# First loads on Pool's queue in a new order, first V tiles together, and the weight means sent through DRAM

## The chip, the cores and the metric

The kernel runs on the 8 cores of one Trainium2 chip. Each core computes 1024 of the 8192 rows, with no exchange between cores. The metric is the device time of the slowest core, in microseconds, as the median of several runs.

## The reference

One layer on x of 8192 rows by 2048 columns:

```python
xn = layernorm(x)
q, k, v = heads(xn @ Wq.T), heads(xn @ Wk.T), heads(xn @ Wv.T)     # 16 heads of 128
s = 30 * tanh((q @ k.T / sqrt(128)) / 30)
s = where((j <= i) & (i - j < 1024), s, min)
attn = softmax(s) @ v @ Wo.T
alpha = mean(|W|, axis=1)                                          # one mean per row of W (2048 x 2048)
ffn = xn @ (where(W >= 0, 1, -1) * alpha).T + bias
y = x + attn * silu(ffn)
```

## The kernel before

A core gets its 1024 own rows and the 1024 rows ahead of them, 16 x tiles of 128 rows. `x_row(t)` maps tile t to rows, own rows first: t = 0 to 7 are the own rows, 8 to 15 the rows ahead. The program is written out by hand for each engine, with semaphores; each engine does its instructions in the order written.

**The opening.** SP's queue loads x tile t into one of six buffers (`NXB`, L173); tile t of 6 and more waits until tile t - 6 has been normalised. VectorE takes the statistics (L549 to L554). Pool computes the reciprocal root (L230), minus the mean times it (L232), and the normalised bf16 tile `xn_tm` (L237). TensorE transposes it in 16 pieces against an identity (L327), ScalarE copies the two halves into `xn_fm` (L483). With xn_fm in place, TensorE makes the projections of two heads at a time, a "group" of 20 tiles of 512 columns. Tile T is counted through the whole program: group g is T = 20g to 20g + 19. A V tile (L345, 32 products) needs two x tiles, a K tile (L335, 16 products) or Q tile (L354) four. In group 0, `block0` gives the order: V, V, K, K for the first 512 own rows (T = 0 to 3), the same for the other 512 (T = 4 to 7), four Q tiles (T = 8 to 11), then V, V, K, K twice for the rows ahead. `follow0(T)` says which x tiles are transposed after tile T: 2 and 3 after T = 0, then one a tile, T + 3. A V tile waits for the evictions of its rows (`xev`). A K or Q tile has no such wait, since earlier ones in the same order cover it. pr_ps has two banks, so tile T waits for the eviction of T - 2 (`bank_free`); in group 0 ScalarE evicts.

TensorE starts with 40 products on a buffer of zeros, and 16 and 4 more around the first two x tiles (`idle_run`, L310). Weights come on Pool's queue (L221), fp32 in DRAM and bf16 in the core, five tiles in a ring: Wv is issued once x0 has landed, Wk after x1 is normalised, Wq after x7, group 1's Wk and Wv after x12 and x14.

**Groups 1 to 7.** TensorE alternates a projection tile of group g with a piece of attention of group g - 1 (`attention`). VectorE evicts (L621 to L628). SP loads the rows of the FFN weight `wfr` in 32 pieces (`nat_load`), VectorE sums their magnitudes (L567) into `asum`, row 128b + p of W in partition p, column b. SP also moves attention's output with transposing DMAs (L194), one for each of 32 steps U.

**The FFN stage.** Four blocks ob of 512 output columns, each with nine slots: first a tile for the means (`T_ffn(ob, 0)`): VectorE makes four diagonal matrices from asum (L572), TensorE multiplies them with `meanm`, all 1/2048 (L449), so that each partition holds the block's 512 means; VectorE copies them to `alpha_b` (L657). Then eight FFN tiles (L457) with the signs of the weights, each multiplied with alpha_b by VectorE (L671), the bias added by Pool (L278), tanh by ScalarE (L531), `gate` by VectorE (L649). The attention of group 7 goes on beside them for the first 20 slots. After that come 32 tiles of the output projection (L470), each with two VectorE instructions and a store.

Of the kernel before, what the change touches and what calls it, by code (L numbers as in the profile page):

```python
# [38 lines left out]
def build_nc():
# [129 lines left out]
    def prog_sync(e):  # L169
        for t in range(16):  # L170
            if t >= NXB:
                e.wait_ge(S["xn_done"], t - NXB + 1)
# [130 lines left out]
    def prog_tensor(e):  # L303

        idle = q_fm[0][:, 0, 0:512]
        e.wait_ge(S["idle_set"], 1)

        def idle_run(n):
            for _ in range(n):
                e.matmul(o_ps[:, 0:2].rearrange("p a b -> p (a b)"), idle[:, 0:128], idle, start=True, stop=True)  # L310
# [439 lines left out]
```

## Time and profile before

| | us |
|---|---|
| median of 3 runs | 964.37 |
| lowest and highest | 962.49, 1105.06 |
| the profiled execution | 963.08 |
| its span on the slowest core | 961.5 |
| spans of the eight cores | 959.3 to 961.5 |
| TensorE busy | 937.8 (98%) |
| VectorE, ScalarE, Pool busy | 352.6, 355.0, 117.7 |
| DMA, mean over the span | 103 GB/s |
| DMA in the first four of the page's 40 slices | 236, 301, 292, 131 GB/s |

The page cuts the span in 40 slices of 24 us. TensorE is busy for 7 and 8 tenths of the first two, and for 9 tenths or more of nearly all after that; the DMA engines are busy for over 9 tenths of the first three. Times in the rows below are microseconds from the span's start on the slowest core, number 6. The profiled execution's own time is 1.6 us above its span.

### The profile page before, as it was taken

The numbers are of one execution on the slowest core, as the hardware profiler recorded it, in microseconds if no ns is written. First come the engines' busy times: TensorE is split into PE (matmuls) and PEld (weight loads), VectorE is DVE, ScalarE is ACT, GpSimd is POOL, SyncE is SP. The second block draws the span as 40 slices with busy tenths as digits, with TensorE's granted clock in tenths as the row PEclk, the third lists the DMA queues.
The fourth block names the chain that finished last, engine by engine and source line by source line (L and its number), as shares of the span: only waits on it lengthen the run. The fifth ranks groups of instructions, "written<-read, shape, count | busy, mean of one in ns | idle before, by whom it ended". The sixth has DMA issues, their size and how long they took to land.

```text
span 961.5 us, 16307 instructions; the slowest of 8 cores (959.3 to 961.5 us)
## 1 busy us (share of the span) xinstructions
PE 937.8 (98%) x6384; PEld 577.9 (60%) x6492; DVE 352.6 (37%) x750; ACT 355.0 (37%) x374; POOL 117.7 (12%) x129
## 2 busy tenths in 40 slices
PE   7899999999999999999999999999999999999998
PEld 3566548755864785586578558656855554444443
DVE  3662023233332322333233333333335575443333
ACT  2355154534434443444444244435436651100000
POOL 4473000000000000000000000000003344420000
PEclk9799999999999999999999999999999999999999
DMA  9996084352334325143441615333042517559972
GB/s 236 301 292 131 1 153 78 59 107 50 73 72 94 73 51 121 49 73 72 94 72 34 118 49 93 72 77 68 6 83 56 94 24 163 88 96 225 226 210 77
DMA packets 40523, 98.75 MB, mean 103 GB/s; under 512 B 20224, under 2 KB 20480, under 8 KB 33280
## 3 DMA queue, kind: packets, MB, share of 16 engines
q0 software_dynamic: 5760, 41.95, 27.0%
q1 hardware_dynamic: 34112, 55.59, 21.0%
q8 instruction: 53, 0.87, 0.4%
q10 hardware_dynamic: 576, 0.17, 0.1%
q14 instruction: 22, 0.18, 0.1%
HBM read 127.05 MB, written 8.39 MB: 141 GB/s over the span
## 4 chain that ended last, share of the span: by engine, by line
PE 94%; DMA 2%; issue 1%; DVE 1%; ACT 1%; POOL 0%; SPq 0%; DVEq 0%; ACTq 0%; POOLq 0%
PE pr_ps L345 23%; PE pr_ps L335 23%; PE pr_ps L354 11%; PE pr_ps L470 11%; PE pr_ps L457 11%; PE o_ps L389 7%; PE s_ps L374 5%; DMA xbuf<-xs 2%; PE s_ps L377 1%; PE s_ps L327 1%; ACT xn_fm L483 0%; PE pr_ps L449 0%; DVE stats L549 0%; POOL xn_tm L237 0%; DVE om L685 0%
## 5 line engine op out<-in xcount | busy, mean ns | idle before, releaser
L492 ACT ACTIVATE s_ps<-s_ps 128x1024 f32<-128x1024 f32 x144 | 145.2, 1008 | 346.6 <-PE s_ps L374 193.9
L345 PE MATMUL pr_ps<-wring,xn_fm 128*128 128x256 bf16 x2048 | 238.4, 276 | 6.8 <-ACT xn_fm L483 3.6
L335 PE MATMUL pr_ps<-xn_fm,wring 128*128 128x512 bf16 x992 | 227.5, 379 | 1.7
L345 PEld LDWEIGHTS pr_ps<-wring,xn_fm 128*128 128x128 bf16 x2048 | 201.8, 99 | 39.4 <-issue 7.5
L335 PEld LDWEIGHTS pr_ps<-xn_fm,wring 128*128 128x128 bf16 x1024 | 99.2, 98 | 111.6
L498 ACT ACTIVATE ebuf<-s_ps 128x1024 bf16<-128x1024 f32 x144 | 147.5, 1025 | 21.2 <-ACT s_ps L492 0.8
L354 PE MATMUL pr_ps<-xn_fm,wring 128*128 128x512 bf16 x496 | 113.4, 379 | 0.8
L457 PE MATMUL pr_ps<-wring,xn_fm 128*128 128x512 bf16 x498 | 112.4, 379 | 0.9
L470 PE MATMUL pr_ps<-wring,o_fm 128*128 128x512 bf16 x501 | 110.1, 379 | 0.6
L621 DVE CAST k_fm<-pr_ps 128x512 bf16<-128x512 f32 x56 | 38.7, 692 | 181.3 <-PE pr_ps L335 181.3
L624 DVE CAST v_aug<-pr_ps 128x512 bf16<-128x512 f32 x56 | 38.7, 692 | 144.9 <-PE pr_ps L345 144.9
L470 PEld LDWEIGHTS pr_ps<-wring,o_fm 128*128 128x128 bf16 x512 | 50.1, 98 | 60.4
L457 PEld LDWEIGHTS pr_ps<-wring,xn_fm 128*128 128x128 bf16 x512 | 49.7, 98 | 58.1 <-issue 0.3
L354 PEld LDWEIGHTS pr_ps<-xn_fm,wring 128*128 128x128 bf16 x512 | 49.6, 98 | 57.8
L374 PE MATMUL s_ps<-q_fm,k_fm 128*128 128x512 bf16 (+3 forms) x254 | 72.9, 339 | 1.4
L389 PEld LDWEIGHTS o_ps<-v_aug,ebuf 128*128 128x128 bf16 x1152 | 67.9, 97 | 7.6 <-issue 1.4
L389 PE MATMUL o_ps<-v_aug,ebuf 128*128 128x129 bf16 x1152 | 70.6, 219 | 1.1 <-DVE ebuf L594 0.7
L549 DVE BATCH_NORM_STATS2 stats<-xbuf 128x6 f32<-128x512 f32 x64 | 39.6, 681 | 26.9 <-DMA xbuf<-xs 26.8
L685 DVE TENSOR_TENSOR om<-pr_ps,xn_fm 128x512 f32<-128x512 f32 x32 | 22.1, 692 | 60.5 <-PE pr_ps L470 60.5
L628 DVE CAST q_fm<-pr_ps 128x512 bf16<-128x512 f32 x28 | 19.4, 692 | 66.2 <-PE pr_ps L354 66.2
L278 POOL TENSOR_TENSOR ubuf<-ubuf,bias_sb 128x512 f32<-128x512 f32 x24 | 36.3, 1512 | 56.5 <-DVE ubuf L671 54.6
L671 DVE TENSOR_TENSOR ubuf<-pr_ps,alpha_b 128x512 f32<-128x512 f32 x32 | 22.1, 691 | 51.9 <-PE pr_ps L457 51.6
(48 smaller groups left out, 457.1 us busy)
## 6 DMA issues: line engine op xcount, KB each, us to landing
xbuf<-xs SPq DMA_DIRECT2D x16, 1024.0 KB, 17.2
nat<-wfr SPq DMA_DIRECT2D x32, 512.0 KB, 6.8
wring<-wv POOLq DMA_DIRECT2D x8, 1024.0 KB, 10.7
wring<-wk POOLq DMA_DIRECT2D x8, 1024.0 KB, 11.0
wring<-wq POOLq DMA_DIRECT2D x8, 1024.0 KB, 11.7
wring<-wf POOLq DMA_DIRECT2D x8, 1024.0 KB, 10.4
wring<-wo POOLq DMA_DIRECT2D x8, 1024.0 KB, 14.5
xr<-xs SPq DMA_DIRECT2D x32, 256.0 KB, 11.6
```

The lines of the kernel that those rows point to most:

```text
L335: m = e.matmul(pr_ps[:, T % 2], w[:, dk, oc * 128:oc * 128 + 128], xn_fm[:, dk, nb * 512:nb * 512 + 512], start=(dk == 0), stop=(dk == 15))
L345: m = e.matmul(pr_ps[:, T % 2, c * 256:c * 256 + 256], xn_fm[:, dk, rows:rows + 128], w[:, dk], start=(dk == 0), stop=(dk == 15))
L354: m = e.matmul(pr_ps[:, T % 2], w[:, dk, oc * 128:oc * 128 + 128], xn_fm[:, dk, 1024 + nb * 512:1024 + nb * 512 + 512], start=(dk == 0), s ...
L374: m = e.matmul(bank[:, 0:cut], k_fm[p][:, h, (kc + s) * 128:(kc + s + 1) * 128], q_fm[p][:, h, q0:q0 + cut], start=True, stop=True)
L389: m = e.matmul(o_ps[:, j, 0:129], ebuf[:, 9 * qB + slot_of(c), j * 128:j * 128 + 128], v_aug[p][:, 4 * qB + c, h, 0:129], start=(c == j), ...
L457: m = e.matmul(pr_ps[:, T % 2], xn_fm[:, dk, 1024 + tc * 128:1024 + tc * 128 + 128], w_half(w_f(ob, dk // 8))[:, dk % 8], start=(dk == 0), ...
L470: m = e.matmul(pr_ps[:, T % 2], o_fm[:, dk, tc * 128:tc * 128 + 128], w_half(w_o(ob, dk // 8))[:, dk % 8], start=(dk == 0), stop=(dk == 15))
L492: e.activation(s_ps[:, b:b + 2], s_ps[:, b:b + 2], AF.Tanh, scale=float(SCALE / CAP)).then_inc(S["tanh_done"], 1)
L498: e.activation(ebuf[:, 2 * k:2 * k + 2], s_ps[:, b:b + 2], AF.Exp, scale=float(CAP)).then_inc(S["exp_done"], 1)
L549: m = e.bn_stats(stats[:, t % 2, 6 * c:6 * c + 6], xbuf[t % NXB][:, 512 * c:512 * c + 512])
L621: m = e.tensor_copy(k_fm[p][:, oc, nb * 512:nb * 512 + 512], pr_ps[:, T % 2])
L624: m = e.tensor_copy(v_aug[p][:, 2 * j:2 * j + 2, :, 0:128], pr_ps[:, T % 2].rearrange("p (c h d) -> p c h d", c=2, h=2))
```

## The change

The kernel does the following otherwise.

- x tiles are loaded by Pool's queue, not SP's. In the order of issue: x0, x1, Wv, x2 to x5, and then x tile t + 6 once tile t is normalised; Wk follows x7, Wq follows x9. SP's queue starts with the first quarter of the bias and the first piece of wfr.
- `tile0` and `follow0` give group 0 a new order: V, V, V, V for the own rows, four K, four Q, then V, V, K, K twice. Two x tiles are transposed after each of T = 0, 1 and 2, one after each of T = 3 to 10.
- VectorE computes minus the mean; Pool normalises as (x + (-mean)) * rstd, in two halves with a semaphore step each, and TensorE waits for each half. Pool's L232 is gone.
- The 60 products on zeros are gone.
- The rows of wfr are read so that partition p has rows 16p to 16p + 15; VectorE scales the sums by 1/2048; SP writes the 128 x 16 means to DRAM after the transposing DMA of U = 26, waits for that, and reads them back as one row of 512 for every partition: alpha0 at once, alpha1 to alpha3 after U = 27. The tiles for the means are gone from the FFN stage, which has 8 slots a block, and so are the diagonals and copies.

The diff, cut to its core:

```diff
-        for t in range(16):
-            if t >= NXB:
-                e.wait_ge(S["xn_done"], t - NXB + 1)
-            e.dma_start(out=xbuf[t % NXB][:], in_=xs[x_row(t):x_row(t) + 128, :]).then_inc(R["x_ld"][t % NXB], 16)
         e.dma_start(out=bias0[:], in_=biasb[:, 0:512]).then_inc(R["bias_ld"][0], 16)
+        def alpha_load(ob):
+            row = means[32 * ob:32 * ob + 32].rearrange("p b -> (p b)")
+            e.dma_start(out=alpha[ob][:], in_=row.partition_broadcast(128)).then_inc(R["alpha_ld"][ob], 16)
...
-            e.dma_start(out=nat[:], in_=wfr[(k // 2) * 128:(k // 2) * 128 + 128,
-                                           (k % 2) * 1024:(k % 2) * 1024 + 1024]).then_inc(R["nat_ld"][0], 16)
+            e.dma_start(out=nat[:], in_=wfr.rearrange("(p b) d -> b p d", b=16)[
+                k // 2, :, (k % 2) * 1024:(k % 2) * 1024 + 1024]).then_inc(R["nat_ld"][0], 16)
...
+            if U == 26:
+
+                e.wait_ge(S["mean_set"], 1)
+                e.dma_start(out=means, in_=asum[:, 1]).then_inc(S["mean_st"], 16)
+                e.wait_ge(S["mean_st"], 16)
+                alpha_load(0)
             if U == 27:
 
+                for ob in range(1, 4):
+                    alpha_load(ob)
...
-        e.wait_ge(R["x_ld"][0], 16)
+        def x_load(t):
+            e.dma_start(out=xbuf[t % NXB][:], in_=xs[x_row(t):x_row(t) + 128, :]).then_inc(R["x_ld"][t % NXB], 16)
+
+        x_load(0)
+        x_load(1)
         load(w_v(0), wv[0])
+        for t in range(2, NXB):
+            x_load(t)
         e.wait_ge(S["half_set"], 1)
         for t in range(16):
             e.wait_ge(S["x_mv"], t + 1)
             e.tensor_tensor(mv[:, t, 3:4], mv[:, t, 5:6], mhalf[:], ALU.pow).then_inc(S["x_rstd"], 1)
             e.wait_ge(S["x_rstd"], t + 1)
-            e.tensor_scalar(mv[:, t, 4:5], mv[:, t, 0:1], mv[:, t, 3:4], -1.0, ALU.mult, ALU.mult).then_inc(
-                S["x_nmr"], 1)
-            e.wait_ge(S["x_nmr"], t + 1)
             if t >= NXT:
                 e.wait_ge(S["xtr_mm"], 2 * (t - NXT + 1))
-            e.tensor_scalar(xn_tm[:, t % NXT], xbuf[t % NXB][:], mv[:, t, 3:4], mv[:, t, 4:5],
-                            ALU.mult, ALU.add).then_inc(S["xn_done"], 1)
+            for half in range(2):
+                c = slice(1024 * half, 1024 * half + 1024)
+                e.tensor_scalar(xn_tm[:, t % NXT, c], xbuf[t % NXB][:, c], mv[:, t, 4:5], mv[:, t, 3:4],
+                                ALU.add, ALU.mult).then_inc(S["xn_done"], 1)
+            if t + NXB < 16:
+                e.wait_ge(S["xn_done"], 2 * (t + 1))
+                x_load(t + NXB)
             if t == 1:
                 load(w_k(0), wk[0])
-            if t == 7:
+            if t == 3:
                 load(w_q(0), wq[0])
...
-        idle_run(40)
...
+    def tile0(T):
+        if T < 4:
+            return "v", T // 2, T % 2
+        if T < 8:
+            return "k", (T - 4) // 2, T % 2
+        if T < 12:
+            return "q", (T - 8) // 2, T % 2
+        return ("v" if T % 4 < 2 else "k"), 2 + (T - 12) // 4, T % 2
 
 
     def follow0(T):
-        if T == 0:
-            return (2, 3)
-        return (T + 3,) if T <= 12 else ()
+        if T < 3:
+            return (2 * T + 2, 2 * T + 3)
+        return (T + 5,) if T <= 10 else ()
...
-            T = T_ffn(ob, 0)
-            bank_free(T)
-            e.wait_ge(S["diag_set"], ob + 1)
-            for j in range(4):
-                m = e.matmul(pr_ps[:, T % 2, j * 128:j * 128 + 128], meanm[:], diag[:, j], start=True, stop=True)
-            m.then_inc(S["proj_mm"], 1)
-            attention(7, 9 * ob)
...
-                e.tensor_tensor(ubuf[:, n % 2], pr_ps[:, T % 2], alpha_b[:], ALU.mult).then_inc(S["ev_dve"], 1)
-                attention(7, 9 * ob + 1 + tc)
-                if tc >= 1:
+                e.tensor_tensor(ubuf[:, n % 2], pr_ps[:, T % 2], alpha[ob][:], ALU.mult).then_inc(S["ev_dve"], 1)
+                attention(7, 8 * ob + tc)
+                if n >= 1:
                     gate(n - 1)
```

## Rows read from the trace of the kernel before

**Rows 1.** The page, busy us, share of the span and instructions of each engine.

```profile
PE 937.8 (98%) x6384; PEld 577.9 (60%) x6492; DVE 352.6 (37%) x750; ACT 355.0 (37%) x374; POOL 117.7 (12%) x129
```

**Rows 2.** Waits of TensorE, whole span: who waited for whom, total us, times, longest.

```profile
PE s_ps L327 <- POOL xn_tm L237: 3.9, 2, 2.9
PE pr_ps L345 <- ACT xn_fm L483: 3.6, 2, 1.9
PE pr_ps L345 <- DMA wring<-wv: 3.2, 1, 3.2
...
PE o_ps L389 <- DVE ebuf L594: 0.7, 1, 0.7
```

**Rows 3.** Timeline of TensorE, 0 to 130: start, duration, what, idle before.

```profile
23.97 5.32 PE L345 MATMUL pr_ps<-wring,xn_fm 128*128 128x256 bf16 x32 [3.20 <-DMA wring<-wv]
...
35.84 6.53 PE L345 MATMUL pr_ps<-wring,xn_fm 128*128 128x256 bf16 x32 [1.72 <-ACT xn_fm L483]
...
58.22 3.65 PE L345 MATMUL pr_ps<-wring,xn_fm 128*128 128x256 bf16 x32 [1.87 <-ACT xn_fm L483]
...
62.81 3.40 PE L335 MATMUL pr_ps<-xn_fm,wring 128*128 128x512 bf16 x15
...
110.67 10.31 PE L335 MATMUL pr_ps<-xn_fm,wring 128*128 128x512 bf16 x47
```

**Rows 4.** Stretches: length, busy of PE, PEld, DVE, ACT, POOL, clock, DMA share, GB/s.

```profile
3.30:6.50 3.20, 3.20 (x9) 1.03 (x7) 0.00 (x0) 0.00 (x0) 0.00 (x0) 1.00 1.05 305
...
36.00:37.00 1.00, 1.00 (x6) 0.75 (x5) 0.79 (x3) 0.00 (x0) 0.00 (x0) 0.50 1.16 352
...
37.00:50.00 13.00, 12.95 (x87) 8.28 (x87) 11.49 (x25) 4.83 (x6) 10.59 (x12) 0.82 1.00 341
...
78.00:88.00 10.00, 9.95 (x73) 5.63 (x73) 0.94 (x6) 4.84 (x6) 4.07 (x5) 1.00 0.98 172
```

**Rows 5.** Timeline of VectorE, 0 to 70: the statistics of x0 and x3.

```profile
7.86 2.47 DVE L549 BATCH_NORM_STATS2 stats<-xbuf 128x6 f32<-128x512 f32 x4 [6.14 <-DMA xbuf<-xs]
...
26.36 2.47 DVE L549 BATCH_NORM_STATS2 stats<-xbuf 128x6 f32<-128x512 f32 x4 [6.65 <-DMA xbuf<-xs]
```

**Rows 6.** Timeline of Pool, 0 to 110: x3's three instructions, and an issue.

```profile
29.61 0.55 POOL L230 TENSOR_TENSOR mv<-mv,mhalf 128x1 f32<-128x1 f32 x1 [6.52 <-DVE mv L554]
30.33 0.26 POOL L232 TENSOR_SCALAR mv<-mv 128x1 f32<-128x1 f32 x1 [0.18 <-POOL mv L230]
30.77 2.05 POOL L237 TENSOR_SCALAR xn_tm<-xbuf,mv 128x2048 bf16<-128x2048 f32 x1 [0.17 <-POOL mv L232]
...
50.74 0.61 POOL L221 DMA_DIRECT2D wring<-wq  x1
```

**Rows 7.** Timeline of ScalarE, 0 to 100: a tile's eviction and an x tile's.

```profile
42.46 0.59 ACT L511 CAST v_aug<-pr_ps 128x512 bf16<-128x512 f32 x1 [6.76 <-PE pr_ps L345]
42.95 1.94 ACT L483 COPY xn_fm<-s_ps 128x1024 bf16<-128x1024 bf16 x2
```

**Rows 8.** Timeline of TensorE, 688 to 860: two of four slots for means, the stage's end.

```profile
714.90 1.11 PE L449 MATMUL pr_ps<-diag,meanm 128*128 128x128 f32 x8
715.85 0.22 PE L374 MATMUL s_ps<-q_fm,k_fm 128*128 128x128 bf16 x1
...
817.40 1.05 PE L449 MATMUL pr_ps<-diag,meanm 128*128 128x128 f32 x8
818.58 27.79 PE L457 MATMUL pr_ps<-wring,xn_fm 128*128 128x512 bf16 x126
846.20 13.98 PE L470 MATMUL pr_ps<-wring,o_fm 128*128 128x512 bf16 x62
```

**Rows 9.** Timeline of SP's queue, 690 to 705.

```profile
699.55 1.24 SPq L194 DMA_TRANSPOSE o_fm<-o_nm  x1
```

**Rows 10.** DMA issues of 690 to 705 and 715 to 719: count, KB, us to landing.

```profile
o_fm<-o_nm SPq DMA_TRANSPOSE x1, 7.0
...
bias_sb<-biasb SPq DMA_DIRECT2D x3, 256.0 KB, 7.9
```

More of the change, by code:

```diff
@@ L48, in build_nc @@
     wfr = nc.dram_tensor("wfr", [D, D], F32, kind="ExternalInput").ap()
+    means = nc.dram_tensor("means", [128, 16], F32, kind="Internal").ap()
     biasb = nc.dram_tensor("biasb", [128, D], F32, kind="ExternalInput").ap()
@@ L86, in build_nc @@
     bias_sb = nc.alloc_sbuf_tensor_at("bias_sb", [128, 3, 512], F32, offset=at(k_fm[0]))
-    diag = nc.alloc_sbuf_tensor_at("diag", [128, 4, 128], F32, offset=at(k_fm[0]) + 6144)
+    alpha_at = [at(alpha_b), at(k_fm[0]) + 6144, at(q_fm[0]), at(q_fm[0]) + 2048]
+    alpha = [nc.alloc_sbuf_tensor_at(f"alpha{i}", [128, 512], F32, offset=alpha_at[i]) for i in range(4)]
     ubuf = nc.alloc_sbuf_tensor_at("ubuf", [128, 2, 512], F32, offset=at(v_aug[0]))
@@ L303, in prog_tensor @@
     def prog_tensor(e):
[L305 to L310, printed above, removed]
-        idle_run(40)
         e.wait_ge(S["ident_ld"], 16)
@@ L325, in x_transpose @@
             for half in range(2):
+                e.wait_ge(S["xn_done"], 2 * t + half + 1)
                 for dk in range(8 * half, 8 * half + 8):
@@ L504, in prog_scalar @@
             e.wait_ge(S["proj_mm"], T + 1)
-            a, i = block0(T)
-            if a is None:
-                oc, qb = i % 2, i // 2
-                e.copy(q_fm[0][:, oc, qb * 512:qb * 512 + 512], pr_ps[:, T % 2]).then_inc(S["ev_act"], 1)
-            elif i < 2:
-                j = 2 * ((a + 2) % 4) + i
+            kind, a, i = tile0(T)
+            nb = (a + 2) % 4
+            if kind == "q":
+                e.copy(q_fm[0][:, i, a * 512:a * 512 + 512], pr_ps[:, T % 2]).then_inc(S["ev_act"], 1)
+            elif kind == "v":
+                j = 2 * nb + i
                 e.copy(v_aug[0][:, 2 * j:2 * j + 2, :, 0:128],
@@ L513, in prog_scalar @@
             else:
-                nb = (a + 2) % 4
-                e.copy(k_fm[0][:, i - 2, nb * 512:nb * 512 + 512], pr_ps[:, T % 2]).then_inc(S["ev_act"], 1)
+                e.copy(k_fm[0][:, i, nb * 512:nb * 512 + 512], pr_ps[:, T % 2]).then_inc(S["ev_act"], 1)
             for t in follow0(T):
@@ L520, in prog_scalar @@
                     e.dma_start(out=tri[:], in_=trih).then_inc(S["const_ld"], 16)
-                    e.dma_start(out=meanm[:], in_=meanh).then_inc(S["const_ld"], 16)
                     e.dma_start(out=vcol_sb[:], in_=vcol).then_inc(S["const_ld"], 16)
@@ L533, in prog_scalar @@
         for ob in range(4):
-            for i in range(9):
-                if i >= 2:
-                    gate(8 * ob + i - 2)
-                elif i == 0 and ob >= 1:
-                    gate(8 * ob - 1)
-                if 9 * ob + i < 18:
-                    group(7, 9 * ob + i)
+            for i in range(8):
+                if 8 * ob + i >= 1:
+                    gate(8 * ob + i - 1)
+                if 8 * ob + i < 18:
+                    group(7, 8 * ob + i)
         gate(31)
     def prog_vector(e):
-        e.memset(q_fm[0][:, 0, 0:512], 0.0).then_inc(S["idle_set"], 1)
+        e.memset(q_fm[0][:, 0, 0:1], 0.0).then_inc(S["idle_set"], 1)
         for t in range(16):
@@ L568, in abs_rows @@
                             apply_absolute_value=True).then_inc(S["abs_row"], 1)
-        def diagonals(ob):
-            for j in range(4):
-                m = e.tensor_scalar(diag[:, j], ident[:], asum[:, 0, 4 * ob + j:4 * ob + j + 1], None, ALU.mult)
-            m.then_inc(S["diag_set"], 1)
         def signs(ob, half):
@@ L629, in prog_vector @@
                 m.then_inc(S["ev_dve"], 1)
-                if g == 7 and t == 18:
-                    e.wait_ge(S["abs_sum"], 1)
-                    e.wait_ge(S["s_mm"], 18 * 7)
-                    diagonals(0)
                 attention(g - 1, t)
@@ L643, in prog_vector @@
                         e.tensor_tensor(asum[:, 0], asum[:, 0], asum[:, 1], ALU.add).then_inc(S["abs_sum"], 1)
+                        e.wait_ge(S["abs_sum"], 1)
+                        e.tensor_scalar(asum[:, 1], asum[:, 0], 1.0 / D, 0.0, ALU.mult, ALU.add).then_inc(
+                            S["mean_set"], 1)
                     elif t in (10, 11):
@@ L724, in _prep_in_maps @@
     ident = np.eye(128, dtype=ml_dtypes.bfloat16)
-    meanm = np.full((128, 128), 1.0 / 2048.0, dtype=np.float32)
     in_maps = []
@@ L738, in _prep_in_maps @@
             "xs": xsc, "wq": wq_b, "wk": wk_b, "wv": wv_b, "wf": wf_b, "wo": wo_b,
-    "wfr": wfr, "biasb": biasb, "vcol": vc, "trih": tri, "identh": ident, "meanh": meanm,
+    "wfr": wfr, "biasb": biasb, "vcol": vc, "trih": tri, "identh": ident,
         })
```

60 lines of the change are left out of this document (20 added, 40 removed).

## The prediction

> **What bounds the kernel now.** I read the busy shares first. TensorE is busy 938 of 961.5 us [rows 1], so nothing but its own work, its clock and its few gaps can move the time. The list of TensorE's waits comes next: what it waits for is x rows through Pool's normalisation, ScalarE's eviction of transposed rows, the first Wv tile, and once a mask of VectorE [rows 2]; apart from the mask all of that lies in the opening. Then the timeline of the opening: tile T=0 starts at 23.97, T=1 at 35.84, the last gap ends at 58.22, T=6 starts at 62.81, and from there on TensorE is dense [rows 3]. Three tiles start at 110.67, so the first tile of group 1 (T=20) starts two pitches of 3.44 later, at 117.55 [rows 3]. Anything that makes T=6 earlier, with the same work behind it, moves the end by as much; anything before it that does not reach T=6 is worth nothing. The 60 idle products before 24 us fill idle time; removing them saves no time by itself.
>
> The opening is fed by the DMA engines, which are full. In a stretch with x rows alone they write 341 GB/s, in one with weights alone 172 GB/s (a weight tile is read as 2 MB and written as 1 MB), and near the start, with x alone, 305 [rows 4]. So a tile of x (1.049 MB) takes 3.07 us, 3.44 at worst, and a weight tile 6.1 us.
>
> **The change, part by part.**
>
> *The order of the loads.* Before, x rows come on SP's queue and weights on Pool's, and the two share the engines. After, one queue holds x0, x1, Wv, x2 to x7, Wk, x8, x9, Wq, x10 to x15. SP now sends the 256 KB of bias and 512 KB of wfr at once, 0.79 MB ahead of or beside x0: 2.3 us that used to lie behind x15. The first x was there at 7.86 [rows 5]; less its own 3.07 that is a lead of 4.8 us. With the rates above the landings are: x1 13.2, Wv 19.3, x3 25.5, x5 31.6, x7 37.8, Wk 43.9, x9 50.0, Wq 56.1, x10 59.2. The first x on Pool's queue is in no row of before. Its lead may be as good as SP's or somewhat worse: Pool needs 0.61 for an issue [rows 6] after its memset, and the page calls its queue a software one. I add 1 us to all: x1 14.2, x3 26.5, x5 32.6, x7 38.8, x9 51.0, x10 60.2. With x at 3.44 throughout, x10 would land at 63.3 without the 1 us. I keep 59.2 and 63.3 as ends and take 60.2, because most of the stretch is like the one at 341 GB/s. The Trainium skill (DMA: Bandwidth & Descriptors, Latency and other measured facts) puts the first byte of a Pool DMA at about 1 us against 0.6 for SP; by that the landings would be 0.4 later than SP's lead gives instead of 1.
>
> *From landing to TensorE.* In before, x3 has landed when its statistics start at 26.36 [rows 5]; Pool's power starts at 29.61 and its normalisation runs from 30.77 to 32.82 [rows 6]. After, VectorE makes the negative mean too, one more instruction on a column, about 0.1; Pool loses its second small instruction and the wait for it (the step from 30.33 to 30.77, 0.44 [rows 6]), and TensorE can start on a half. By x3's clock the second half would be ready at 32.5, TensorE starts on it 0.25 later and needs 0.5 for its 8 transposes at full clock. From landing it is 6.2 us to the normalised row, 6.9 to the next tile, and with 1.0 for ScalarE's last half 7.9 until the row is evicted. That gives T=6, which follows the transposes of x10 in TensorE's fixed order, a start of 60.2 + 6.9 = 67.1.
>
> *Pool's own pace.* Per x tile Pool now has 0.72 (power and wait), 2.05 (two halves), about 0.2 of waits and 0.6 for issuing the next load, about 3.6, and once each 0.6 more for Wk and Wq. That is above the 3.07 at which x2 to x7 land, so it falls behind by half a microsecond a tile there; VectorE, 3.25 from the start of the statistics to Pool's power in before [rows 5, 6], only just keeps up. Followed through: x3 normalised at 33.3, x4 37.3, x5 40.9, x6 44.6, x7 48.2, x8 54, x9 57.7. The 6.1 us holes that Wk and Wq leave let it catch up, so x10 isn't delayed by it.
>
> *TensorE's order.* The four V tiles of the own rows come first, two x tiles ahead of each. A V tile waits until both x tiles are evicted; a K tile does not, and before it was two K tiles that filled TensorE while x was evicted. ScalarE needs 0.49 for a tile's cast and then 1.94 for two halves of one x tile [rows 7], so for two x tiles 4.4 after the end of a tile. T=0: Wv at 20.3, x1 evicted 14.2 + 7.9, and 0.7 more for transposes at the low clock, so start near 22.9. With the idle products gone it runs at 1.2 GHz, twice the pitch of 3.44: about 6.9, end 29.8. T=1 needs x3 evicted: 33.3 + 0.25 + 0.6 + 1.0, start 35.2, which is before's 35.84 again. Before, this tile took 6.53, at a granted clock of 0.50 for most of it [rows 3, 4]; taken so, it ends at 41.7. Then x4 and x5 are transposed, ScalarE's 4.4 ends at 46.2, T=2 runs 46.3 to 49.9, the same once more for x6 and x7, T=3 runs 54.5 to 58.1, x8, T=4 from 59.0, x9, T=5 from 63.4, x10, T=6 from 67.7. With T=1 at the full clock all is 2 to 3 us earlier and x10 is what T=6 waits for (67.1). Both limits meet; I take 67.5.
>
> *The opening's sum.* Before, T=6 at 62.81 had seven x tiles still to transpose behind it, after it has five. From 62.81 to 110.67 there are 12 tiles and those seven, (47.86 - 12 x 3.44) / 7 = 0.94 each, so 1.9 less. T=20 starts at 67.5 + 54.74 - 1.9 = 120.3 instead of 117.55: 2.8 us lost. The gaps of the opening aren't removed but moved: the pair of evictions before T=2 and T=3, and x10 behind Wq, are late next. Ends: 1 us gained (x10 at 57, all full clock) to 9 lost (rival one).
>
> *No products for the means.* Removed are four slots of eight short matmuls (the page counts 32 instructions), VectorE's 16 diagonals and 4 copies. A slot costs TensorE 0.95 (714.90 to 715.85) up to 1.20 (817.40 to 818.58, where nothing else stands between) [rows 8]; four give 4.1 by their middle, 3.8 to 4.8 by the ends. Also the 0.7 wait for a mask of VectorE [rows 2]: VectorE stood there for a tanh and the copy ahead of the masks; with a whole tile in each slot the mask has one pitch of 3.45 more, so it goes. Sum 4.8 us gained, ends 4.0 and 5.3. It is on the path, as TensorE waits for nothing else there [rows 2]. VectorE's instructions weren't limits otherwise, and their removal is worth nothing; nor is that of meanm's load on ScalarE's queue.
>
> *The means through DRAM.* SP sends them at U=26, after the transposing DMA issued at 699.55 for 1.24 [rows 9]. A DMA there took 7.0 to land, beside a weight load; a 256 KB one 7.9 [rows 10]. So the means are in DRAM by 700.8 + 7.0 = 707.8 at worst and alpha0 in the core by 715.7. The first product with it, at the end of T=160, now wants it at 714.90 + 3.45 = 718.4; two PSUM banks give another 3.9 before TensorE stops. Cost nothing, with 2.8 us of cover and 6.7 to TensorE. The wait on SP holds only the next transposing DMA, at 716. Alpha1 to 3 are issued around 717 and wanted from about 748. The other way to form the row sums (another order of rows) reads the same bytes.
>
> **Sum.** -4.8 + 2.8 = -2.0 us. The profiled execution took 963.08 (span 961.5 and 1.6 around it); it lies between the two undisturbed runs of 962.49 and 964.37, whose second is the stated median. Forecast 961.1.
>
> **Rivals.**
>
> *One, slower than before: the clock.* TensorE idles 2.5 to 3 us before T=1, T=2 and T=3. In before, the gaps of 3.20 and 1.72 us were followed by tiles of 5.32 and 6.53 instead of 3.65, but the gap of 1.87 at 58.22 was not [rows 3]. If T=2 and T=3 also run at 1.2 GHz, each loses about 3 us, T=6 starts near 73.7, the opening loses 9.0, and the total is +4.2: 967.3. It decides from the point where T=6 starts later than 62.81 + 1.9 + 4.8 = 69.5. The Trainium skill (TensorE: Matmul & The Clock Gate, Loop structure matters more than you think) warns of just this, a wait for data between groups of matmuls that lets the engine go cold. Chance 0.2.
>
> *Two, the opening gains.* If one queue in order loses nothing to sharing, at 355 GB/s throughout, and bias and wfr slip in between, x takes 2.96 and a weight tile 5.9, x10 lands at 4.8 + 11 x 2.96 + 3 x 5.9 = 55.1, or 57.4 with all of them ahead, and T=6 starts at 62.0 to 64.3 if T=1 to T=3 run earlier too. Against 62.81 + 1.9 that is 2.7 to 0.4 us gained: total -7.5 to -5.2, 955.6 to 957.9. For it: the 341 was reached with two queues in use. Against: the pairs of evictions. Chance 0.2.
>
> *Three, Pool's queue can't carry the x rows.* Pool never had seven loads in flight in before. Should it hold Pool at an issue, or feed x at the 172 GB/s of the weights, x10 would come 11 x 3.0 = 33 us later and the time be near 994. Against: the weights' rate is that of 2 MB read. Chance 0.04.
>
> *Four, alpha0 is late* by more than its cover: some 2 to 4 us at one place, 963 to 965. Chance 0.04.
>
> **Chances.** The forecast, a net -4 to +1 (959 to 964), has 0.52. The range 956 to 967.5 takes in nearly all of that, most of rival one, rival four and half of rival two. Over 2% is 19 us, about what a measurement of this kernel can tell from no change; only rival three gets there. Faster 0.01, same 0.95, slower 0.04.
>
> **What would show it.** T=0 near 23 at half clock; T=1 still near 35; T=2 and T=3 each behind a wait for ScalarE's eviction; a wait for x10's normalisation ahead of T=6 near 67; T=20 near 120.3; the stretch from the first to the last tile of the FFN 4.8 us shorter than its 131.3 (714.90 to 846.20 [rows 8]); alpha0 landing by 716. The forecast is wrong if T=6 starts before 65 or after 70, if a Pool DMA issue takes several us, or if TensorE waits at T=162.

## The result

The changed kernel took 967.21 us (median of 6 runs), the kernel before 964.10 (6 runs, taken together with it). The ratio is 1.0035, with a 95% interval of 1.0023 to 1.0046: 0.35% slower, clear of noise, and within the 2% band. The forecast was 961.1, so faster. One run of each kernel was disturbed (1150.81 and 1105.06) and is left out of the ratio. The profiled execution of the changed kernel has a span of 965.7 us on its slowest core, number 1, against 961.5.

The page of the changed kernel, busy time of each engine, the clock by slices, and the chain that ended last:

```profile
PE 929.1 (96%) x6400; PEld 570.3 (59%) x6400; DVE 345.6 (36%) x747; ACT 355.1 (37%) x374; POOL 127.6 (13%) x145
...
PEclk9889999999999999999999999999999999999999
...
PE 95%; DMA 2%; POOL 1%; DVE 1%; ACT 1%; issue 1%; DVEq 0%; POOLq 0%; ACTq 0%
```

TensorE is busy for 8.7 us less than in [rows 1] and still ends later. The 8.7 is no saving of work: the products on zeros, which are gone, were alone busy for 16.05 us in the kernel before. It waits more, and the clock in the second and third slice is lower than in the rest. Its waits, as in [rows 2]:

```profile
PE s_ps L340 <- POOL xn_tm L256: 23.3, 6, 17.8
PE pr_ps L358 <- ACT xn_fm L486: 8.1, 4, 2.8
PE pr_ps L460 <- DVE wring L574: 0.5, 1, 0.5
```

The 17.8 is the wait for the first x tile, which the idle products used to cover. What answers to [rows 2] is the second row: 8.1 us for ScalarE's eviction of x tiles instead of 3.6, and two of its four waits are of 2.8. The timeline of TensorE's opening, to be laid beside [rows 3] (V tiles are L358, transposes L340, K tiles L348):

```profile
25.52 5.11 PE L358 MATMUL pr_ps<-wring,xn_fm 128*128 128x256 bf16 x32 [1.25 <-ACT xn_fm L486]
...
34.25 0.61 PE L340 MATMUL s_ps<-ident,xn_tm 128*128 128x128 bf16 x8 [2.51 <-POOL xn_tm L256]
35.42 1.01 PE L340 MATMUL s_ps<-ident,xn_tm 128*128 128x128 bf16 x8 [0.57 <-POOL xn_tm L256]
37.68 5.84 PE L358 MATMUL pr_ps<-wring,xn_fm 128*128 128x256 bf16 x32 [1.25 <-ACT xn_fm L486]
43.35 1.95 PE L340 MATMUL s_ps<-ident,xn_tm 128*128 128x128 bf16 x32
48.11 5.32 PE L358 MATMUL pr_ps<-wring,xn_fm 128*128 128x256 bf16 x32 [2.81 <-ACT xn_fm L486]
53.27 1.95 PE L340 MATMUL s_ps<-ident,xn_tm 128*128 128x128 bf16 x32
58.02 5.32 PE L358 MATMUL pr_ps<-wring,xn_fm 128*128 128x256 bf16 x32 [2.81 <-ACT xn_fm L486]
...
72.77 3.62 PE L348 MATMUL pr_ps<-xn_fm,wring 128*128 128x512 bf16 x16
...
118.83 10.52 PE L348 MATMUL pr_ps<-xn_fm,wring 128*128 128x512 bf16 x48
```

T=6 starts at 72.77 instead of 62.81, and T=20 at 118.83 + 2 x 3.44 = 125.7 instead of 117.55: the opening lost 8.2 us. The stretches of T=1, T=2 and T=3 (columns as in [rows 4]) show at what clock:

```profile
37.70:43.50 5.80, 5.80 (x35) 4.28 (x36) 5.49 (x14) 0.00 (x0) 4.88 (x6) 0.61 1.04 192
48.10:53.40 5.30, 5.29 (x35) 4.05 (x36) 3.27 (x8) 0.00 (x0) 4.25 (x5) 0.68 1.05 232
58.00:63.30 5.30, 5.28 (x35) 4.05 (x36) 0.57 (x1) 0.00 (x0) 4.09 (x5) 0.68 0.99 339
```

A mean of 0.61 to 0.68 between the levels 0.50 and 1.00 means that the greater part of each tile ran at 1.2 GHz. In the kernel before one V tile behind the start did so, here three.

The FFN stage is shorter. Its first tile starts at 723.28 and the output projection at 850.40 (the timeline of TensorE, first and last row below), 127.12 us instead of the 131.30 of [rows 8]: 4.2 gained.

```profile
723.28 1.89 PE L460 MATMUL pr_ps<-wring,xn_fm 128*128 128x512 bf16 x8
...
850.40 110.67 PE L473 MATMUL pr_ps<-wring,o_fm 128*128 128x512 bf16 x512
```

8.2 lost and 4.2 gained make 4.0, against 4.2 between the two spans; the medians differ by 3.1. The question for the chip is what cost the opening 8.2 us: the clock, the order of the tiles, Pool's queue, Pool's own pace, the bias and wfr in front, or the idle products that are gone.

### The profile page after: what moved, and what is told of

The parts are those of the page before. It is cut to its first block, busy times and chain, and to the rows that moved or that the text cites. A ratio compares the mean times of both kernels' runs of the same rounds, so it can differ in the third digit from the quotient of the medians.

```text
span 965.7 us, 16215 instructions; the slowest of 8 cores (963.3 to 965.7 us)
## 1 busy us (share of the span) xinstructions
PE 929.1 (96%) x6400; PEld 570.3 (59%) x6400; DVE 345.6 (36%) x747; ACT 355.1 (37%) x374; POOL 127.6 (13%) x145
## 4 chain that ended last, share of the span: by engine, by line
PE 95%; DMA 2%; POOL 1%; DVE 1%; ACT 1%; issue 1%; DVEq 0%; POOLq 0%; ACTq 0%
PE pr_ps L358 23%; PE pr_ps L348 23%; PE pr_ps L473 11%; PE pr_ps L367 11%; PE pr_ps L460 11%; PE o_ps L402 7%; PE s_ps L387 5%; DMA xbuf<-xs 2%; PE s_ps L340 1%; PE s_ps L390 1%; ACT xn_fm L486 1%; POOL xn_tm L256 0%; DVE stats L548 0%; DVE wring L574 0%; POOL xbuf L240 0%
## 5 line engine op out<-in xcount | busy, mean ns | idle before, releaser
L358 PE MATMUL pr_ps<-wring,xn_fm 128*128 128x256 bf16 x2048 | 240.7, 277 | 8.1 <-ACT xn_fm L486 8.1
L348 PE MATMUL pr_ps<-xn_fm,wring 128*128 128x512 bf16 x1024 | 231.0, 379 | 0.0
L358 PEld LDWEIGHTS pr_ps<-wring,xn_fm 128*128 128x128 bf16 x2048 | 202.8, 99 | 42.5 <-issue 8.9
L348 PEld LDWEIGHTS pr_ps<-xn_fm,wring 128*128 128x128 bf16 x1024 | 99.1, 98 | 111.7
L367 PE MATMUL pr_ps<-xn_fm,wring 128*128 128x512 bf16 x512 | 114.6, 379 | 0.0
L460 PE MATMUL pr_ps<-wring,xn_fm 128*128 128x512 bf16 x512 | 113.9, 379 | 0.5 <-DVE wring L574 0.5
L460 PEld LDWEIGHTS pr_ps<-wring,xn_fm 128*128 128x128 bf16 x512 | 49.7, 98 | 58.8 <-issue 0.9
L387 PE MATMUL s_ps<-q_fm,k_fm 128*128 128x512 bf16 (+3 forms) x288 | 80.6, 344 | 0.0
L653 DVE TENSOR_TENSOR ubuf<-pr_ps,alpha 128x512 f32<-128x512 f32 x32 | 22.1, 692 | 59.0 <-PE pr_ps L460 58.9
```

What stands on the lines that cost most here:

```text
L348: m = e.matmul(pr_ps[:, T % 2], w[:, dk, oc * 128:oc * 128 + 128], xn_fm[:, dk, nb * 512:nb * 512 + 512], start=(dk == 0), stop=(dk == 15))
L358: m = e.matmul(pr_ps[:, T % 2, c * 256:c * 256 + 256], xn_fm[:, dk, rows:rows + 128], w[:, dk], start=(dk == 0), stop=(dk == 15))
L367: m = e.matmul(pr_ps[:, T % 2], w[:, dk, oc * 128:oc * 128 + 128], xn_fm[:, dk, 1024 + nb * 512:1024 + nb * 512 + 512], start=(dk == 0), s ...
L387: m = e.matmul(bank[:, 0:cut], k_fm[p][:, h, (kc + s) * 128:(kc + s + 1) * 128], q_fm[p][:, h, q0:q0 + cut], start=True, stop=True)
L460: m = e.matmul(pr_ps[:, T % 2], xn_fm[:, dk, 1024 + tc * 128:1024 + tc * 128 + 128], w_half(w_f(ob, dk // 8))[:, dk % 8], start=(dk == 0), ...
```

## The experiments

Each was timed in 3 rounds beside the kernel before. A ratio is to the kernel before, with its 95% interval. T=6 is TensorE's start of that tile on the profiled core.

### The gaps filled

```diff
             for t in follow0(T):
                 x_transpose(t)
+                if 2 <= t < 8:
+                    idle_run({2: 11, 3: 5, 4: 9, 5: 4, 6: 5, 7: 5}[t])
```

> The changed kernel with idle products on zeros put into TensorE's gaps of the opening: 11 and 5 behind the transposes of x2 and x3, 9 and 4 behind x4 and x5, 5 and 5 behind x6 and x7. Theory (the clock and the pairs of evictions hold the opening back): T=1, T=2 and T=3 take 3.65 us instead of 5.84, 5.32 and 5.32; then Pool's pace of 4.34 us a tile is next, T=6 starts near 70.2 instead of 72.77, T=20 near 123.2 instead of 125.7, the time is 2.5 us less, 964.7. Rival (Pool's pace and the landings alone set T=6, the clock is hidden): T=6 stays within 1 us of 72.8 and the time at 967. If the clock were all, T=6 would come 5.5 us earlier and the time be 961.7.

Measured: 964.90 us, ratio 1.0009 (0.9999 to 1.0019). T=6 starts at 69.54. The timeline of TensorE:

```profile
37.03 3.65 PE L366 MATMUL pr_ps<-wring,xn_fm 128*128 128x256 bf16 x32 [0.17 <-ACT xn_fm L496]
...
46.36 3.65 PE L366 MATMUL pr_ps<-wring,xn_fm 128*128 128x256 bf16 x32 [0.50 <-ACT xn_fm L496]
...
55.03 3.65 PE L366 MATMUL pr_ps<-wring,xn_fm 128*128 128x256 bf16 x32 [0.28 <-ACT xn_fm L496]
...
67.92 0.61 PE L348 MATMUL s_ps<-ident,xn_tm 128*128 128x128 bf16 x8 [0.54 <-POOL xn_tm L256]
69.10 0.61 PE L348 MATMUL s_ps<-ident,xn_tm 128*128 128x128 bf16 x8 [0.57 <-POOL xn_tm L256]
```

All three tiles are back at 3.65, and T=6 comes 3.2 us earlier though 5.5 us of tile time were saved. Two waits that the low clock had hidden come out. T=2 and T=3 now start 8.67 us apart, which is twice the 4.34 that Pool takes for an x tile; up to T=3 that takes 1.5 us. Then the transposes of x10 wait for Pool, and from T=3 to T=6 that takes 1.4. So the clock is a cause, worth 2.3 us of time, and what stands behind it takes the rest.

### Bias and wfr held back

```diff
+        e.wait_ge(S["xn_done"], 20)
         e.dma_start(out=bias0[:], in_=biasb[:, 0:512]).then_inc(R["bias_ld"][0], 16)
```

> The changed kernel, but SP holds the first quarter of the bias and the first piece of wfr back until ten x tiles are normalised. Theory (0.79 MB ahead of x0 shifts the whole chain, and nothing in the opening has slack): x0's statistics start 2.3 us earlier than 12.38, T=1 to T=6 and T=20 move by about the same, time 964.9. Rival (the clock or Pool's pace decides, the landings have slack): x0 moves but T=6 does not, time 967.

Measured: 965.44 us, ratio 1.0015 (1.0005 to 1.0025). x0's statistics start at 8.85, x3's at 25.76 instead of 28.24, T=1 at 35.78, T=6 at 70.70: 2.1 us earlier, and 1.8 of it in the time. The first x tile gained more, 3.5 us, but T=1 waits for x3. The chain of the opening has no slack for a later x3.

### Both together

> Both of the first two experiments together: gaps of the opening filled with idle products, and bias and wfr held back. Theory (with the clock kept, T=6 waits for x10, which has landed at 62.7 behind Wq; 2.3 us less ahead of it brings it to 60.4): T=6 near 67.3 instead of 69.5, T=20 near 120.2, time 962.6. Rival (with the clock kept Pool's pace of 4.34 us a tile is the limit from x2 on): the gain over the filled kernel is the same or larger, since Pool starts earlier too, but then no wait for a landing stands before x10; what tells them apart is whether Pool stood idle before x10's normalisation.

Measured: 963.62 us, ratio 0.9998 (0.9988 to 1.0008). T=6 starts at 67.34, as expected. VectorE stood idle for 6.12 us before x10's statistics, and Pool for 3.32 before x10's reciprocal root. The timeline of VectorE, x9, x10 and x13:

```profile
50.98 2.47 DVE L559 BATCH_NORM_STATS2 stats<-xbuf 128x6 f32<-128x512 f32 x4 [1.00 <-DMA xbuf<-xs]
...
60.26 2.47 DVE L559 BATCH_NORM_STATS2 stats<-xbuf 128x6 f32<-128x512 f32 x4 [6.12 <-DMA xbuf<-xs]
...
74.31 2.47 DVE L559 BATCH_NORM_STATS2 stats<-xbuf 128x6 f32<-128x512 f32 x4 [2.13 <-DMA xbuf<-xs]
```

So with the clock kept it is x10's landing behind Wq that T=6 waits for, as the forecast had it, not Pool's pace; that pace shows at T=2 and T=3, 8.69 us apart. The time is 1.0 above the expected 962.6: the bias and wfr now come between x11 and x13, VectorE waits 2.13 for x13, and TensorE about 1 us for it ahead of T=9. What is held back has to be paid later.

### The idle products back where they were

```diff
+        idle_run(40)
...
         x_transpose(0)
+        idle_run(16)
         x_transpose(1)
+        idle_run(4)
```

> The changed kernel with the 40, 16 and 4 idle products back where the kernel before had them, at the start and around the first two x tiles. Theory (they end before the gaps that cost the clock, those ahead of T=1, T=2 and T=3): T=0 may run faster, T=1 to T=3 still take over 5 us each, T=6 stays near 72.8, time 967 within 1. Rival (their removal is what cost the clock): T=1 to T=3 at 3.65 and the time near 962 to 965.

Measured: 967.50 us, ratio 1.0038 (1.0025 to 1.0051). The timeline of TensorE:

```profile
26.81 3.65 PE L367 MATMUL pr_ps<-wring,xn_fm 128*128 128x256 bf16 x32 [0.85 <-ACT xn_fm L497]
...
37.87 5.76 PE L367 MATMUL pr_ps<-wring,xn_fm 128*128 128x256 bf16 x32 [1.25 <-ACT xn_fm L497]
...
48.23 5.32 PE L367 MATMUL pr_ps<-wring,xn_fm 128*128 128x256 bf16 x32 [2.80 <-ACT xn_fm L497]
```

T=0 runs at full clock again, and nothing is gained by it, as TensorE then waits for x3 all the same. Taking the 60 products out cost nothing.

### The old order of tiles

```diff
     def tile0(T):
-        if T < 4:
-            return "v", T // 2, T % 2
-        if T < 8:
-            return "k", (T - 4) // 2, T % 2
-        if T < 12:
+        if 8 <= T < 12:
             return "q", (T - 8) // 2, T % 2
-        return ("v" if T % 4 < 2 else "k"), 2 + (T - 12) // 4, T % 2
+        U = T if T < 8 else T - 4
+        return ("v" if U % 4 < 2 else "k"), U // 4, U % 2
...
-        if T < 3:
-            return (2 * T + 2, 2 * T + 3)
-        return (T + 5,) if T <= 10 else ()
+        if T == 0:
+            return (2, 3)
+        return (T + 3,) if T <= 12 else ()
...
         for t in range(2, NXB):
             x_load(t)
+            if t == 3:
+                load(w_k(0), wk[0])
...
-            if t == 1:
-                load(w_k(0), wk[0])
```

> The changed kernel with group 0 in the old order of tiles: V, V, K, K for each half of the own rows, two x tiles after T=0 and one after each later tile; Wk is issued on Pool's queue right behind x3 so that it is there for T=2. Queue, halves, bias and the means stay as changed. Theory (the four V tiles in front, with their pairs of evictions and cold gaps, cost the opening its 8 us): T=1 still starts near 37.7, the K tiles then fill the wait, T=6 starts near 63 to 64, T=20 at 118 to 119, time 959.5 to 961. Rival (the loads on Pool's queue or Pool's pace of 4.34 us a tile cost it): T=20 stays beyond 123 and the time beyond 964.

Measured: 961.01 us, ratio 0.9970 (0.9957 to 0.9982). The timeline of TensorE from T=1 to T=6, and T=18 (V tiles L355, K tiles L345):

```profile
37.93 5.81 PE L355 MATMUL pr_ps<-wring,xn_fm 128*128 128x256 bf16 x32 [1.25 <-ACT xn_fm L483]
43.58 1.06 PE L337 MATMUL s_ps<-ident,xn_tm 128*128 128x128 bf16 x16
44.48 3.62 PE L345 MATMUL pr_ps<-xn_fm,wring 128*128 128x512 bf16 x16
...
59.58 3.65 PE L355 MATMUL pr_ps<-wring,xn_fm 128*128 128x256 bf16 x32 [1.86 <-ACT xn_fm L483]
...
63.97 3.62 PE L345 MATMUL pr_ps<-xn_fm,wring 128*128 128x512 bf16 x16
...
111.82 10.52 PE L345 MATMUL pr_ps<-xn_fm,wring 128*128 128x512 bf16 x48
```

T=1 starts and runs as in the changed kernel, and T=20 comes 7.0 us earlier (118.7). Queue, halves, bias in front, no idle products: all that is as changed, and only the order differs, with Wk's place. The two K tiles T=2 and T=3 do the work during which ScalarE evicts x4 and x5, and x6's eviction lies under the V tile T=4. The one gap left between T=1 and T=6, 1.86, is x7's, and it is followed by a tile at full clock. The order of the tiles is the cause of most of the lost time, 7.0 of the opening's 8.2 us and 6.2 of the time. The rows divide the 7.0: the changed kernel spent 3.3 us more on T=2 and T=3, at the low clock, and waited 2.81 twice for ScalarE where 1.86 is left here, 3.8 more. That makes 7.1, with T=1 at the low clock in both.

### Order and bias

> The third experiment (changed kernel with tiles in the order V, V, K, K and Wk behind x3) with bias and wfr held back as in the second. No idle products. Theory (the 0.79 MB costs what it cost in the second experiment, about 2 us): T=1 near 36 at the low clock, T=6 near 61.9, T=20 near 116.6, time 958.9. It splits the best version's 957.2 into this and the filled gaps with Wk later. Rival (nothing of it reaches T=6, since Pool and the Wk hole hold x4 anyway): 961.

Measured: 958.89 us, ratio 0.9951 (0.9937 to 0.9966), T=6 at 61.55, T=20 at 109.40 + 6.88 = 116.3. The two gains add up: 2.1 us of time here, 1.8 by itself.

### x on SP's queue

```diff
+        for t in range(16):
+            if t >= NXB:
+                e.wait_ge(S["xn_done"], 2 * (t - NXB + 1))
+            e.dma_start(out=xbuf[t % NXB][:], in_=xs[x_row(t):x_row(t) + 128, :]).then_inc(R["x_ld"][t % NXB], 16)
         e.dma_start(out=bias0[:], in_=biasb[:, 0:512]).then_inc(R["bias_ld"][0], 16)
...
-        x_load(0)
-        x_load(1)
+        e.wait_ge(R["x_ld"][0], 16)
         load(w_v(0), wv[0])
-        for t in range(2, NXB):
-            x_load(t)
...
-            if t + NXB < 16:
-                e.wait_ge(S["xn_done"], 2 * (t + 1))
-                x_load(t + NXB)
```

> The changed kernel with the x tiles back on SP's queue and bias and wfr behind them; Wv after x0's landing, Wk and Wq on Pool's queue where they are, order of tiles, halves and means as changed. To be read against the changed kernel with bias and wfr held back (965.4, T=1 at 35.8, T=6 at 70.7). Theory (which queue carries x matters little): T=1 near 36 to 37, T=2 and T=3 behind pairs of evictions and at 5.3 us, T=6 near 71, time 965 to 966.5. Rival (Pool's queue or its issues cost the opening): T=6 2 us or more earlier than 70.7, time under 963.5.

Measured: 970.74 us, ratio 1.0066 (1.0047 to 1.0085), T=6 at 74.97. Both expectations missed, on the same side: this placing of the loads matters, and Pool's one queue is better by 5.3 us in time and 4.3 at T=6 for this order of tiles. The timeline of VectorE shows the cost, x3 to x6:

```profile
26.01 2.47 DVE L543 BATCH_NORM_STATS2 stats<-xbuf 128x6 f32<-128x512 f32 x4 [6.19 <-DMA xbuf<-xs]
34.33 2.47 DVE L543 BATCH_NORM_STATS2 stats<-xbuf 128x6 f32<-128x512 f32 x4 [5.16 <-DMA xbuf<-xs]
37.82 2.47 DVE L543 BATCH_NORM_STATS2 stats<-xbuf 128x6 f32<-128x512 f32 x4 [0.33 <-issue]
47.66 2.47 DVE L543 BATCH_NORM_STATS2 stats<-xbuf 128x6 f32<-128x512 f32 x4 [6.68 <-DMA xbuf<-xs]
```

With two queues Wk and Wq, issued behind x1 and x3 as in the changed kernel, share the engines with x4 and x6, and x6's statistics start at 47.66; on Pool's queue, with the bias held back too, they start at 35.90. One stretch of both runs (columns as in [rows 4]), first this one and then the one with bias and wfr held back, has the engines full in either and far less written here, as in [rows 4] where weights came:

```profile
18.00:34.00 16.00, 9.50 (x77) 7.08 (x74) 4.56 (x12) 4.82 (x6) 7.41 (x9) 1.00 1.02 229
...
18.00:34.00 16.00, 10.07 (x77) 7.49 (x78) 9.96 (x23) 5.59 (x6) 9.22 (x12) 0.97 1.00 342
```

On one queue Wk and Wq stand behind x7 and x9; on a queue of their own they come as soon as they are issued. No run held them back there, so what is shown is the cost of weights that come too early, not that of a second queue as such. Here Pool also issues nothing between the tiles: its normalisations start 3.13 us apart (51.76, 54.89, 58.01), against 4.34 in the changed kernel.

### No halves

```diff
-            for half in range(2):
-                c = slice(1024 * half, 1024 * half + 1024)
-                e.tensor_scalar(xn_tm[:, t % NXT, c], xbuf[t % NXB][:, c], mv[:, t, 4:5], mv[:, t, 3:4],
-                                ALU.add, ALU.mult).then_inc(S["xn_done"], 1)
+            e.tensor_scalar(xn_tm[:, t % NXT], xbuf[t % NXB][:], mv[:, t, 4:5], mv[:, t, 3:4],
+                            ALU.add, ALU.mult).then_inc(S["xn_done"], 1)
```

> The changed kernel with each x tile normalised in one instruction and one semaphore step, as before, not in halves. Theory (a half matters only where TensorE waits for x: T=1 comes about 0.7 later, since 16 transposes at the low clock follow the whole instead of 8; Pool saves 0.32 a tile): T=1 near 38.4, time 967.2 to 968. Rival (the halves cost more on Pool than they bring): T=6 earlier than 72.8, time under 966.5.

Measured: 966.88 us, ratio 1.0034 (1.0022 to 1.0047), where the changed kernel has 1.0035. T=1 starts at 37.78, against 37.68. The halves are worth nothing that can be measured in the time. Pool needs 2.37 us for two halves and 2.05 for the whole, so x3 is ready at 35.28 in halves and at 34.86 as a whole, and this takes back what the early start on a first half brings. In the profiled execution T=6 even starts 0.9 earlier without them (71.91), since T=1 took 4.93 and not 5.84; the times don't show it.

### The part on the means alone

The kernel before with the whole FFN side of the diff (wfr's rows, scaling, the DRAM round trip, 8 slots a block) and nothing of the opening.

> The kernel before with nothing but the part on the means: rows of wfr in the new order, means through DRAM, no tiles for the means in the FFN stage. Theory (the two parts add up): the opening is that of before, T=20 near 117.5, the FFN stage 127.1 instead of 131.3, time 4.2 us under before, 959.9. Rival (the gain of the FFN stage in the changed kernel hangs on something else that was changed, such as the later start): less than 3 us gained.

Measured: 959.29 us, ratio 0.9951 (0.9935 to 0.9967). The opening is that of before (T=18 starts at 110.82, T=20 at 117.7), the FFN stage takes 127.11 us (715.27 to 842.38), as in the changed kernel, and the time is 4.7 us less than the 963.97 of the runs beside it. So the gain of this part doesn't hang on the opening, and it alone beats both kernels. The opening's part was not timed alone.

### The same with filled gaps

```diff
         x_transpose(1)
-        idle_run(4)
+        idle_run(18)
...
             for t in follow0(T):
                 x_transpose(t)
+                if t < 4:
+                    idle_run({2: 12, 3: 7}[t])
```

> The kernel before with the part on the means (as in the fifth experiment) and more idle products: 18 instead of 4 ahead of T=0, 12 behind the transposes of x2 and 7 behind those of x3. x stays on SP's queue. Theory (in the kernel before, T=1 at 6.2 us instead of 3.65 is what the low clock costs, and x4 to x7 are there in time): T=1 at 3.65, T=5 2.4 us earlier than 58.58, time 957. Rival (x4 to x7 land too late for it to pass on): 959.

Measured: 960.63 us, ratio 0.9964 (0.9950 to 0.9978): not faster than without the filling. T=1 runs in 3.65, and then:

```profile
36.04 3.65 PE L358 MATMUL pr_ps<-wring,xn_fm 128*128 128x256 bf16 x32 [0.21 <-ACT xn_fm L490]
41.70 1.05 PE L340 MATMUL s_ps<-ident,xn_tm 128*128 128x128 bf16 x16 [2.01 <-POOL xn_tm L250]
42.81 5.08 PE L348 MATMUL pr_ps<-xn_fm,wring 128*128 128x512 bf16 x15
```

x4 isn't there, TensorE waits 2.01, and T=2 takes the low clock instead. The transposes of x4 start at 41.70, and in the kernel before they started at 42.21, right behind the slow T=1: it was nearly covered by x4's landing, so its clock cost next to nothing. My theory fell here; the rival held.

### A version that beats both

The changed kernel with the old order of tiles, Wk behind x5, the bias held back, and idle products at the start and in the gaps up to T=1 (40 at the start, 8 and 5 around x1, 9, 11 and 5 around x2 and x3).

> A version meant to beat both kernels: changed kernel with the old order V, V, K, K, Wk on Pool's queue behind x5, bias and wfr held back, idle products at the start and in the gaps up to T=1. Theory: T=0 and T=1 at 3.65 us, T=1 near 35, K tiles behind it, T=6 near 59 to 60, T=20 near 114, time 955 to 957. Rival (Pool's pace of 4.34 us a tile now holds TensorE from x4 on): T=6 not before 62, time 958 or more.

Measured: 957.19 us, ratio 0.9930 (0.9915 to 0.9946), 6.4 us faster than the kernel before and 10 faster than the changed one. The timeline of TensorE (V tiles L365, K tiles L355):

```profile
34.98 3.65 PE L365 MATMUL pr_ps<-wring,xn_fm 128*128 128x256 bf16 x32 [0.17 <-ACT xn_fm L499]
38.48 1.06 PE L347 MATMUL s_ps<-ident,xn_tm 128*128 128x128 bf16 x16
39.58 3.40 PE L355 MATMUL pr_ps<-xn_fm,wring 128*128 128x512 bf16 x15
...
47.79 0.61 PE L347 MATMUL s_ps<-ident,xn_tm 128*128 128x128 bf16 x8 [0.46 <-POOL xn_tm L256]
...
55.83 3.65 PE L365 MATMUL pr_ps<-wring,xn_fm 128*128 128x256 bf16 x32 [1.86 <-ACT xn_fm L499]
...
60.43 3.40 PE L355 MATMUL pr_ps<-xn_fm,wring 128*128 128x512 bf16 x15
```

T=6 was expected at 59 to 60 and came at 60.43, T=20 at 108.28 + 6.88 = 115.2 for 114, since x6 comes a little late behind Wk.

## Why the prediction was wrong

The forecast was 961.1 with a loss of 2.8 us in the opening and a gain of 4.8 in the FFN stage. The first was 8.2, the second 4.2. The time lies in the stated range, near its upper end, on the wrong side of the kernel before. It is the case of the first rival, which had a chance of 0.2 and gave 967.3. T=6 after 70 was named as a sign that the forecast is wrong, and it came at 72.77.

**The step that failed** is in TensorE's order: "T=2 runs 46.3 to 49.9, the same once more for x6 and x7, T=3 runs 54.5 to 58.1". The working had itself put gaps of nearly 3 us ahead of these tiles, had T=1 at the low clock by before's example, and then took T=2 and T=3 at the full clock. They took 5.32 each instead of 3.65, 3.3 us together. The example of before that spoke for the full clock was the gap of 1.87 at 58.22 [rows 3]; the gaps here were of 2.81. The filled gaps show that it is the clock: same order, same loads, 3.65 three times. With the gaps filled the time was 964.90, not to be told from the kernel before, so this step alone doesn't make up the miss.

**A second term was too small: T=1's start**, 37.68 instead of 35.2. x3's statistics start at 28.24, where I had 26.5, and Pool had it normalised at 32.91 + 2.37 = 35.28 instead of 33.3. Two sizes stand behind it. The lead of Pool's queue is no worse than SP's: x0's statistics start at 7.99 to 8.85 in the four runs with x on Pool's queue and bias and wfr held back, and at 7.86 to 8.96 in the four with x on SP's. The microsecond that I added for Pool can't be seen in them. The 0.79 MB in front cost more than its 2.3 at x0 (3.5) and 2.1 to 2.5 later.

The terms add up: 67.7 by the order's working, + 2.5 for T=1's start, - 0.7 because T=1 took 5.84 and not 6.53, + 3.3 for T=2 and T=3, is 72.8, and 72.77 was measured. In the run with the gaps filled and bias and wfr held back both misses are mended, and T=6 starts at 67.34 where 67.5 was forecast. Its time of 963.62 is still 2.5 above 961.1: 2.2 of that are T=20, 1.0 later than forecast by the wait for x13, the 0.6 that the FFN stage gains less, and 0.6 of the kernel before, which took 963.64 beside it where the forecast counted from 963.08. T=0 started at 25.52, 2.6 later than forecast, and took 5.11 instead of 6.9; it had slack, since T=1 waits for x3.

**Pool's pace** was put at 3.6 us a tile and is 4.34. The timeline of Pool in the changed kernel, x4:

```profile
36.96 0.59 POOL L250 TENSOR_TENSOR mv<-mv,mhalf 128x1 f32<-128x1 f32 x1
37.79 2.37 POOL L256 TENSOR_SCALAR xn_tm<-xbuf,mv 128x1024 bf16<-128x1024 f32 x2 [0.24 <-POOL mv L250]
40.72 0.58 POOL L240 DMA_DIRECT2D xbuf<-xs  x1 [0.56 <-POOL xn_tm L256]
41.33 0.57 POOL L250 TENSOR_TENSOR mv<-mv,mhalf 128x1 f32<-128x1 f32 x1
```

The halves cost 0.32 more, and the wait for the own result before the next load is 0.56, not 0.2. Half of the argument held: from 31.55 to 62.99 Pool waits for no x tile, so the hole behind Wk was not enough to catch up, but behind Wq it stands idle for 3.05 us, and x10 was not delayed by it. With the gaps filled the pace held T=2 and T=3.

**The landing of x10** was right in kind: with the clock kept, T=6 waits for it, and with bias held back too it moves with it (67.34). In the changed kernel its statistics start at 62.73 (60.2 forecast), but TensorE was later than that and nothing waited.

**ScalarE's pairs of evictions** came out to a tenth: from T=1's end to T=2's start 4.6 us forecast, 48.11 - 43.52 = 4.59 measured.

**The FFN stage** gained 4.2 instead of 4.8. The wait for the mask is gone as forecast, but a new one of 0.47 came, TensorE on the signs of the weights (the row of L460 above), ahead of the last block's first tile, where a slot for the means had stood. The four slots were 0.95 (714.90 to 715.85), 0.89 (749.41 to 750.30), 0.90 (785.94 to 786.84) and 1.18 (817.40 to 818.58) in the kernel before, 3.9 together where the sum had 4.1. With 0.73 for the mask and less the 0.47 that gives the 4.2. (The middle of the two slots that the sum names would have been 4.3, not 4.1.)

**The means through DRAM** cost nothing, as forecast. They were issued at 709.29 and landed 6.2 later, alpha0 was issued at 715.56 and landed 3.2 later, at 718.8, and VectorE's first product with it starts at 727.01: 8.2 us of cover where 2.8 were forecast, as both DMAs landed sooner than the bounds taken for them. The DMA issues of that stretch:

```profile
means<-asum SPq DMA_DIRECT2D x1, 8.0 KB, 6.2
...
alpha<-means SPq DMA_DIRECT2D x1, 256.0 KB, 3.2
```

**The rivals.** One came true in kind; its T=6 was 73.7, its opening's loss 9.0. Its parts differ: I gave 3 us to each slow tile, they took 1.7, and the late T=1 made up the rest. That its 967.3 lies within 0.1 of 967.21 is luck: it forecast 4.2 us more than a kernel before of 963.08, and measured were 3.1 more than 964.10. The Trainium skill (TensorE: Matmul & The Clock Gate, Loop structure matters more than you think) names long waits between matmuls as what makes the engine go cold. The trace agrees, three tiles behind waits at a mean clock of 0.61 to 0.68. Two is out for the order as changed. With the old order and bias held back the opening does gain, 1.3 us (T=20 at 116.3), but not at the 355 GB/s that this rival took: the stretches with x alone show 337 to 350. Three is out: seven loads in flight didn't hold Pool, the four x issues behind Wv took 2.12 together, and between 24 and 37 us, with x2 to x5 coming, the DMA engines wrote 337 GB/s. Four is out, as alpha0 had landed 8.2 us before its use.

Between T=1 and T=6 TensorE waited for nothing but ScalarE's evictions in the changed kernel. What remains open is what the order would cost if these evictions were faster, since with the clock kept Pool's pace and x10's landing came out; no run took the evictions away.

## What to carry to other kernels

When work is grouped by kind, look at what the other kind had been covering: here the K tiles, which need no fresh eviction, were the filling for the V tiles' waits. With four V tiles in a row there were three gaps behind T=0 where there had been two, and each was followed by a tile at the low clock, where one had been. A low clock costs only where nothing else is late behind it: fill such a gap and look at which wait comes out. Several changes that are handed in together should be timed apart; here one of them alone gained 0.5%, and by difference the other lost more than that.

## What was not expected of the hardware

- One queue in the order of need was better than two. With the same order of tiles, x tiles on SP's queue beside the weights on Pool's cost 5.3 us against all on Pool's queue (970.74 and 965.44). The weights, wanted later, took the full engines from the x tiles wanted first: 229 GB/s were written between 18 and 34 us instead of 342, and x6's statistics started at 47.66 instead of 35.90.
- Software-made loads on Pool's queue led no later than SP's: x0's statistics at 7.99 to 8.85 against 7.86 to 8.96.
- On Pool, a DMA that waits for Pool's own last instruction starts 0.56 us behind it, and each tile of x then cost 4.34 us instead of 3.13 with its issue.
- The granted clock in the records reads 1.00 from the start to its first fall, also over T=0 of the changed kernel, which took 5.11 us where the same tile behind idle products took 3.65. Up to that first fall the lengths of the matmuls tell more than that column.
